# One signal per step from TensorE in a pipelined expert loop, and another order of ScalarE's copies

## The chip, the cores and the metric

The kernel runs on one core of one Trainium2 chip. Its engines work side by side, each with an instruction stream of its own: TensorE (PE; PEld is its weight load), VectorE (DVE), ScalarE (ACT), GpSimd (POOL) and SyncE (SP, which here issues DMAs). They meet through semaphores: an instruction raises one when it ends, and another engine waits until it has reached a number. The metric is the time of one execution on the device, in microseconds, lower is better.

## What is computed

The reference is two layers in sequence, each an attention-like mixer and a feed-forward part with layer norms, on 2048 rows of 128 numbers. The part in question is the first layer's routed feed-forward: 64 experts, each row goes to 8 of them, and each expert is a small gated network:

```
def _mlp(x, gw, uw, dw):
    return jax.nn.silu(x @ gw.T) * (x @ uw.T) @ dw.T
rw = _route(x, gate_w, gate_bias)                       # 8 of 64 experts per row, with weights
expert_out = jax.vmap(lambda gw_, uw_, dw_: _mlp(x, gw_, uw_, dw_))(Wg, Wu, Wd)
routed = jnp.einsum('eth,te->th', expert_out, rw)
shared = _mlp(x, Sg, Su, Sd)
```

The inner width is 88. After it comes attention with 16 heads on the four sequences, then a three-stage network with weights of plus and minus one.

## The kernel before

The first 128 rows go through all experts densely. For the other 15 tiles of 128 rows, GpSimd scatters each row to a buffer in HBM (`xd`), sorted by expert, in blocks of 128 rows that belong to one expert each; results come back through another buffer (`od`), from where rows are fetched and summed with their weights.

The **pair loop** goes over these blocks two at a time. There are `NPAIR` = 128 pairs, of which the first `SKIP` = 4 are left out, so 124 run. It is software-pipelined by hand: step `s` does four things on TensorE, for four different pairs, in this order (function `pe_pair`, lines 1594 to 1628):

- `down` (L1604): the second product of pair s - 6, from `hmT`, into PSUM bank 6 or 7;
- the transposes of `hm` (L1612) of pair s - 4, into bank 4 or 5;
- the gate and up products (L1617) of pair s - 2, from `xbT`, into bank 2 or 3;
- the transposes of the fetched rows `xin` (L1627) of pair s, into bank 0 or 1.

Each of the four is two matrix operations, and each pair of banks alternates with the step. ScalarE (`act_pair`, L721) copies the result out (`ob`, which is part of `big`, L731), copies `hmT` (L737), and makes Silu of the gate (`sg`, L741). VectorE (`dve_pair`, L1143) multiplies Silu with the up half (`hm`, L1148) and then copies `xbT` (L1152); in its free time it works out weights (L1132 to L1141) and, in steps 80 to 127, adds up fetched result rows (L1169). The order in each engine's stream is the order of the code, and an instruction that waits holds what stands behind it on its engine.

What TensorE waits for in step s: `th_copied` (the `hmT` copy made in step s - 2), `acc_done` (the result copy of step s - 2, whose bank `down` writes again), `hm_ready` and `x_copied` (made by VectorE in step s - 2), and `ld`, the DMA of the rows. Before the change it raises four semaphores a step: `d_ready`, `th_ready`, `gu_ready`, `xt_ready`, each with the last matrix operation of its group.

Steps 0 to 15 and 112 to 133 are written out in the code; steps 16 to 111 are 12 bodies of a hardware loop, 8 steps each, so it turns 11 times. At the start of a body TensorE loads twelve expert numbers into registers (`load_ids`), and four more in three of the steps; the addresses of the weights come from them.

In steps 116, 118 and 120 TensorE does work for the following attention between `down` and the `hm` transposes: the transposes of a normalised sequence (L1661), the q product and the k product (L1667), into the bank of the previous step's result (lines 1669 to 1685: `beside` waits for that result's copy, and the next step's `down` waits in `beside_copied` until the extra work is copied out). ScalarE copies them out behind `beside(s)` in `act_pair` (L754 for x; L762 and L763 for q and k each). In steps 112 and 113 it also fills a piece of `arena` (L769). VectorE splits q in step 120 and k in step 122 into three parts (L1182, L1186, L1188), while GpSimd sums a tile of rows (L570 to L573). SP's stream then has, in this order: the stores of quads 2 and 3 of the last body but one (`quad_out`, a quad being two pairs; the second waits for the result copy of step 125), the writes of the q and k parts to HBM (`write_parts`, L322), the loads of the first head group from there (`load_stack`, L335), two more stores, and the signal `stack_ready` (L340). For that signal TensorE waits in step 130, before the first score product (`max_scores`, L1712), whose maxima VectorE takes (L1226).

Of the kernel before, what the change touches and what calls it, by code (L numbers as in the profile page):

```python
# [11 lines left out]
P = 128  # L12
ALU = mybir.AluOpType
ACT = mybir.ActivationFunctionType
# [18 lines left out]
def build(nc, x, layer_in, layer_state, w_out, b_out,  # L33
# [4 lines left out]
    NT = T // P  # L38
# [4 lines left out]
    I2 = w_gu.shape[2]  # L43
    I = I2 // 2
    KI = INNER_ROWS
# [4 lines left out]
    TILES = (NT // 2 - DENSE, NT // 2)  # L50
# [3 lines left out]
    BLOCKS = [-(-n // BODY) * BODY for n in NEEDED]  # L54
    LEFT_OUT = (BLOCKS[0] - NEEDED[0]) // 4 * 4
    QSKIP, SKIP = LEFT_OUT // 4, LEFT_OUT // 2
# [4 lines left out]
    NPAIR = NB // 2  # L61
# [5 lines left out]
    GU, TH, DN = 2, 4, 6  # L67
# [59 lines left out]
    with ExitStack() as ctx:  # L127
# [3 lines left out]
        def sem(name):  # L131
            return ctx.enter_context(nc.semaphore(name))
# [151 lines left out]
        s_sc = [[sem(f"s_sc{f}{r}") for r in range(AHEAD_ROWS[f])] for f in range(2)]  # L284
        g_in = [sem(f"g_in{r}") for r in range(TOP_K)]
        rows_back, comb, summed, s_wk = sem("rows_back"), sem("comb"), sem("summed"), sem("s_wk")
        xt_ready, x_copied, s_sh = sem("xt_ready"), sem("x_copied"), sem("s_sh")
        gu_ready, sg_ready, hm_ready = sem("gu_ready"), sem("sg_ready"), sem("hm_ready")
        th_ready, th_copied, d_ready, acc_done = sem("th_ready"), sem("th_copied"), sem("d_ready"), sem("acc_done")
        dg_ready, dsg_ready, dhm_ready = sem("dg_ready"), sem("dsg_ready"), sem("dhm_ready")  # L290
# [52 lines left out]
        def _(sp):  # L343
# [42 lines left out]
            QUADS = [n // 4 for n in BLOCKS]  # L386

            def quad_in(r, body, src, at):
                sp.wait_ge(xt_ready, body * 8 + (2 * r + 2))
                sp.dma_start(xin[:, r], src[:, bass.ds(at, 1)].rearrange("p a j m -> p (a j) m")).then_inc(ld[r], 16)  # L390

            def quad_out(r, body, dst, at):
# [37 lines left out]
                quad_out(r + 2, sum(BODIES) - 2, oq[1], QUADS[1] - 6 + r)  # L430
            for o in range(2):
                write_parts(sp, 0, o)
            sp.wait_ge(d_ready, NT + (BLOCKS[0] + untouched * TILES[1]) // 2)
            for o in range(2):
                load_stack(sp, 0, o)
            for r in range(4):
                if r == 2:
                    stacked(sp, 0)
                quad_out(r, sum(BODIES) - 1, oq[1], QUADS[1] - 4 + r)
            sp.wait_ge(d_ready, NT + NPAIR)  # L440
            for o in range(2):
                load_stack(sp, 1, o)
            stacked(sp, 1)
# [197 lines left out]
        def _(act):  # L641
# [79 lines left out]
            def act_pair(s, u, earlier=0, beside=None):  # L721

                static = isinstance(s, int)
                if not static or DN + SKIP <= s:
                    quad, part = (u - DN) // 2 % 4, (u - DN) % 2
                    if part == 0 and (not static or s >= DN + 8):

                        act.wait_ge(stq[quad], 16 * ((s - DN) // 8) if static else earlier * 16 + (32 if u >= DN else 16))
                    act.wait_ge(d_ready, s + (NT - DN + 1))  # L730
                    act.activation(ob[:, quad, 2 * part:2 * part + 2], ps[:, 6 + (u - DN) % 2, 0:2 * M].rearrange("p (a m) -> p a m", a=2),  # L731
                                   ACT.Copy).then_inc(acc_done, 1)
                if beside is not None:
                    beside(s)
                if not static or TH + SKIP <= s < NPAIR + TH:
                    act.wait_ge(th_ready, s + (NT - TH + 1))
                    act.activation(hmT[0:KI, (u - TH) % 2], ps[0:KI, 4 + (u - TH) % 2, 0:2 * P].rearrange("p (a i) -> p a i", a=2),  # L737
                                   ACT.Copy).then_inc(th_copied, 1)
                if not static or GU + SKIP <= s < NPAIR + GU:
                    act.wait_ge(gu_ready, s + (NT - GU + 1))  # L740
                    act.activation(sg[:, (u - GU) % 2], ps[:, 2 + (u - GU) % 2, 0:2 * I2].rearrange("p (a i) -> p a i", a=2)[:, :, 0:I],  # L741
                                   ACT.Silu).then_inc(sg_ready, 1)

            for s0 in (0, 8):
                for u in range(8):
# [27 lines left out]
            act.wait_ge(s_wa, 16 * 9)  # L773
            act.wait_ge(s_below, 1)
            act.wait_ge(s_under, 1)
            act.wait_ge(d_ready, NT + (BLOCKS[0] + untouched * TILES[1]) // 2)
            def beside(s):

                what, b = WITH_PAIRS.get(s, ("", 0))
# [109 lines left out]
        def _(v):  # L889
# [253 lines left out]
            def dve_pair(s, u):  # L1143

                static = isinstance(s, int)
                if not static or GU + SKIP <= s < NPAIR + GU:
                    v.wait_ge(sg_ready, s + (NT - GU + 1))
                    v.tensor_tensor(hm[:, (u - GU) % 2, :, 0:I], sg[:, (u - GU) % 2],  # L1148
                                    ps[:, 2 + (u - GU) % 2, 0:2 * I2].rearrange("p (a i) -> p a i", a=2)[:, :, I:I2], ALU.mult).then_inc(hm_ready, 1)
                if not static or SKIP <= s < NPAIR:  # L1150
                    v.wait_ge(xt_ready, s + 1)
                    v.tensor_copy(xbT[:, u % 2], ps[:, u % 2, 0:2 * P].rearrange("p (a m) -> p a m", a=2)).then_inc(x_copied, 1)  # L1152

            def dve_body(t, s0, back=None):
# [260 lines left out]
        @block.tensor  # L1415
        def _(pe):
            pe.wait_ge(s_idf, 16)
            pe.sem_inc(xt_ready, SKIP)

            def turn(k, src):  # L1420

# [172 lines left out]
            def pe_pair(s, u, expert, load=None, beside=None, copied=None):  # L1594

                static = isinstance(s, int)
                if not static or DN + SKIP <= s:
                    pe.wait_ge(th_copied, s + (NT - DN + 1))
                    pe.wait_ge(acc_done, s - (DN - 1))  # L1600
                    if copied is not None:
                        copied(s - 1)
                    for a in range(2):
                        ins = pe.matmul(ps[:, 6 + (u - DN) % 2, M * a:M * a + M], hmT[0:KI, (u - DN) % 2, a],  # L1604
                                        wd_s[0:KI, bass.ds(expert(2 * (u - DN) + a), 1), :].rearrange("p a n -> p (a n)"), start=True, stop=True)
                    ins.then_inc(d_ready, 1)
                if beside is not None:
                    beside(s)
                if not static or TH + SKIP <= s < NPAIR + TH:
                    pe.wait_ge(hm_ready, s + (NT - TH + 1))  # L1610
                    for a in range(2):
                        ins = pe.transpose(ps[0:KI, 4 + (u - TH) % 2, P * a:P * a + P], hm[:, (u - TH) % 2, a], idf[:])  # L1612
                    ins.then_inc(th_ready, 1)
                if not static or GU + SKIP <= s < NPAIR + GU:
                    pe.wait_ge(x_copied, s - (GU - 1))
                    for a in range(2):
                        ins = pe.matmul(ps[:, 2 + (u - GU) % 2, I2 * a:I2 * a + I2], xbT[:, (u - GU) % 2, a],  # L1617
                                        wgu_s[:, bass.ds(expert(2 * (u - GU) + a), 1), :].rearrange("p a n -> p (a n)"), start=True, stop=True)
                    ins.then_inc(gu_ready, 1)
                if load is not None:  # L1620
                    load()
                if not static or SKIP <= s < NPAIR:
                    quad, part = u // 2, u % 2
                    if part == 0:
                        pe.wait_ge(ld[quad], 16 * (s // 8) + 16 if static else s // 8 * 16 + 16)
                    for a in range(2):
                        ins = pe.transpose(ps[:, u % 2, P * a:P * a + P], xin[:, quad, 2 * part + a], idf[:])  # L1627
                    ins.then_inc(xt_ready, 1)

            def pe_pairs(first, s0, pairs, beside=None, copied=None, last=None):  # L1630

# [341 lines left out]
```

## Time and profile before

| | |
|---|---|
| median of 3 runs | 655.8 us (653.91 to 658.35) |
| the profiled execution | 651.9 us; span 650.2 us from its first to its last instruction |
| TensorE, mean granted clock | 0.970 of full speed |
| busy, share of the span | PE 583.6 us (90%), PEld 366.3 (56%), DVE 479.9 (74%), ACT 399.9 (62%), POOL 372.3 (57%) |
| chain that ended last, by engine | PE 62%, DVE 18%, POOL 10%, issue 5%, ACT 4%, DMA 2% |
| pair loop, from the first row transpose to the last `down` | about 131.7 to 329.0 us |

The spans are of one execution. Times of single rows count from its first instruction. The recorded end of a matrix operation is modelled and reaches into the next one, so successive starts, not durations, tell how long one takes.

### The profile page before, as it was taken

To read this page: it belongs to the slowest core of one execution; us is meant where nothing else is said; L and a number is where in the kernel's file an instruction comes from. 1 tells how busy PE (TensorE), PEld (TensorE's weight loads), DVE (VectorE), ACT (ScalarE), POOL (GpSimd) and SP (SyncE) were. 2 spreads that over 40 slices of the span, in tenths; PEclk is the share of its full clock that TensorE was granted. 3 is DMA by queue.
4 is the path that set the end of the run, shared out by engine and by line. 5 is a ranking of instruction groups with operands and counts; after the bars stand their busy time and mean duration, and the time that the engine had idled before them with its cause. 6 is when DMAs were issued, how large, how long until landed. Compare 5 with 4: busy or idle time off the path is not lost.

```text
span 650.2 us, 13130 instructions
## 1 busy us (share of the span) xinstructions
PE 583.6 (90%) x3712; PEld 366.3 (56%) x3713; DVE 479.9 (74%) x1238; ACT 399.9 (62%) x900; POOL 372.3 (57%) x401
## 2 busy tenths in 40 slices
PE   4957898999999999998868999799999999898994
PEld 2435666789999999997732333233332334344542
DVE  4887563655666557776888888698878886779886
ACT  3613544456666666667496777477777777875641
POOL 5107777777777467757447777876573000145552
PEclk9868899999999999999996999899999999999998
DMA  9999891268777688886553443144122100000001
GB/s 264 409 311 248 313 311 53 86 191 230 222 221 220 180 211 221 227 223 162 165 144 80 134 129 70 35 135 106 39 91 87 39 1 2 2 1 1 17 17 33
DMA packets 98716, 91.52 MB, mean 141 GB/s; under 512 B 9872, under 2 KB 83696, under 8 KB 97776
## 3 DMA queue, kind: packets, MB, share of 16 engines
q1 hardware_dynamic: 90704, 75.01, 38.8%
q0 software_dynamic: 7680, 15.74, 9.1%
q8 instruction: 21, 0.34, 0.2%
q10 hardware_dynamic: 288, 0.23, 0.2%
q14 instruction: 23, 0.19, 0.1%
HBM read 45.14 MB, written 45.61 MB: 140 GB/s over the span
## 4 chain that ended last, share of the span: by engine, by line
PE 62%; DVE 18%; POOL 10%; issue 5%; ACT 4%; DMA 2%; POOLq 0%; DVEq 0%; ACTq 0%
PE ps L1617 11%; PE ps L1604 8%; PE ps L1732 6%; PE ps L1722 6%; PE ps L1712 4%; PE ps L1612 4%; PE ps L1627 4%; DVE mx L1226 4%; POOL arena L558 3%; PE ps L1531 3%; PE ps L1526 3%; DVE arena L1344 2%; DVE st L900 2%; DVE xt L910 2%; PE ps L1546 1%
## 5 line engine op out<-in xcount | busy, mean ns | idle before, releaser
L1226 DVE TENSOR_REDUCE mx<-ps 128x2 f32<-128x1024 f32 x128 | 150.8, 1218 | 30.2 <-PE ps L1712 29.5
L803 ACT ACTIVATE big<-ps 128x512 f32<-128x512 f32 x256 | 141.2, 598 | 41.8 <-PE ps L1722 39.1
L542 POOL DMA_INDIRECT xd<-xt,idx x120 | 120.8, 1007 | 38.8 <-issue 35.8
L1617 PE MATMUL ps<-arena,xbT 128*128 x496 | 94.9, 314 | 0.0
L558 POOL DMA_INDIRECT big<-od,idx x72 | 71.4, 991 | 35.5 <-issue 19.9
L1722 PE MATMUL ps<-arena 128*128 128x512 bf16 (+1 forms) x256 | 86.4, 391 | 5.3 <-ACT big L803 4.4
L1148 DVE TENSOR_TENSOR hm<-sg,ps 128x176 f32<-128x176 f32 x124 | 41.8, 337 | 63.3 <-ACT sg L741 62.4
L1712 PE MATMUL ps<-arena 125*128 125x512 bf16 (+1 forms) x256 | 70.8, 390 | 9.4 <-DVE mx L1226 9.2
L1604 PE MATMUL ps<-arena,hmT 96*128 x496 | 77.1, 278 | 1.1 <-ACT hmT L737 1.1
L731 ACT ACTIVATE big<-ps 128x256 f32<-128x256 f32 x124 | 47.5, 383 | 47.3 <-PE ps L1604 46.4
L1617 PEld LDWEIGHTS ps<-arena,xbT 128*128 128x128 f32 x496 | 74.1, 190 | 1.0 <-issue 0.9
L1722 PEld LDWEIGHTS ps<-arena 128*128 128x128 bf16 (+1 forms) x256 | 20.7, 97 | 85.9 <-ACT big L803 43.2
L1732 PE MATMUL ps<-big,keep 128*32 128x512 f32 x512 | 69.0, 611 | 0.0
L1604 PEld LDWEIGHTS ps<-arena,hmT 96*128 96x128 f32 x496 | 65.3, 191 | 3.7 <-issue 2.0
L558 POOL DMA_INDIRECT arena<-od,idx x48 | 46.5, 970 | 30.6 <-DMA od<-big 14.5
L486 POOL TENSOR_SCALAR rstd<-mv 128x4 f32<-128x4 f32 x20 | 5.4, 271 | 92.7 <-DVE mv L903 92.6
L1794 PE MATMUL ps<-arena 128*128 128x512 bf16 x240 | 54.1, 380 | 2.3 <-DVE arena L1336 2.3
L741 ACT ACTIVATE sg<-ps 128x176 f32<-128x176 f32 x124 | 39.3, 317 | 21.7 <-PE ps L1617 17.3
L1152 DVE COPY xbT<-ps 128x256 f32<-128x256 f32 x124 | 51.8, 418 | 0.7 <-PE ps L1627 0.7
L1612 PE MATMUL ps<-idf,hm 128*96 128x128 f32 x248 | 47.7, 273 | 2.5 <-DVE hm L1148 2.5
L1712 PEld LDWEIGHTS ps<-arena 125*128 125x128 bf16 (+1 forms) x256 | 23.2, 98 | 45.7 <-DVE mx L1226 20.6
L1627 PE MATMUL ps<-idf,big 128*128 128x128 f32 x248 | 47.5, 273 | 0.9 <-issue 0.5
(222 smaller groups left out, 992.6 us busy)
## 6 DMA issues: line engine op xcount, KB each, us to landing
big<-xd SPq DMA_DIRECT2D x62, 256.0 KB
od<-big SPq DMA_DIRECT2D x62, 256.0 KB
arena<-scr SPq DMA_DIRECT2D x96, 96.0 KB
xd<-zeros SPq DMA_DIRECT2D x1, 8192.0 KB, 29.5
xd<-zeros SPq DMA_DIRECT2D x1, 7680.0 KB, 29.2
arena<-w_gu SPq DMA_DIRECT2D x4, 1408.0 KB, 23.8
arena<-w_d SPq DMA_DIRECT2D x4, 768.0 KB, 19.4
scr<-places SPq DMA_DIRECT2D x8, 384.0 KB, 2.7
```

The lines of the kernel that those rows point to most:

```text
L542: pool.indirect_dma_start(out=xd[f], out_offset=bass.IndirectOffsetOnAxis(ap=idx[:, t, k:k + 1], axis=0), in_=xt[:, t], in_offset=None).th ...
L558: pool.indirect_dma_start(out=slot[:, k], out_offset=None, in_=od[f], in_offset=bass.IndirectOffsetOnAxis(ap=idx[:, t, k:k + 1], axis=0)). ...
L803: act.activation(ering[:, HG * (mt % 2) + h], ps[:, 4 + h % 2, :], ACT.Exp, scale=SCALE).then_inc(exp_ready, 1)
L1226: v.tensor_reduce(mx[:, k, TB * h + 2 * a:TB * h + 2 * a + 2], ps[:, 2 * a:2 * a + 2, :], AX_X, ALU.max).then_inc(s1_free, 1)
L1604: ins = pe.matmul(ps[:, 6 + (u - DN) % 2, M * a:M * a + M], hmT[0:KI, (u - DN) % 2, a], wd_s[0:KI, bass.ds(expert(2 * (u - DN) + a), 1), : ...
L1612: ins = pe.transpose(ps[0:KI, 4 + (u - TH) % 2, P * a:P * a + P], hm[:, (u - TH) % 2, a], idf[:])
L1617: ins = pe.matmul(ps[:, 2 + (u - GU) % 2, I2 * a:I2 * a + I2], xbT[:, (u - GU) % 2, a], wgu_s[:, bass.ds(expert(2 * (u - GU) + a), 1), :]. ...
L1627: ins = pe.transpose(ps[:, u % 2, P * a:P * a + P], xin[:, quad, 2 * part + a], idf[:])
L1712: ins = pe.matmul(ps[:, c, :], flat(kst[0:KM, head(i, h), P * c:P * c + P]), flat(qst[0:KM, head(i, h), :]), start=True, stop=True)
L1722: pe.matmul(ps[:, 4 + h % 2, :], flat(qst[:, head(i, h), P * mt:P * mt + P]), flat(kst[:, head(i, h), :]), start=True, stop=True).then_inc ...
L1732: ins = pe.matmul(ps[32 * h:32 * h + 32, 6, :], vs[:, k, mt, h], ering[:, HG * (mt % 2) + h], start=(mt == 0), stop=(mt == TB - 1))
L1794: ins = pe.matmul(ps[:, n % FC, :], w, h1[b % 2][:, part, kk] if layer else xp[:, part, L * b:L * b + L], start=(kk == 0 and part == 0), s ...
```

## The change

TensorE raises one semaphore, `pair_step`, with the last matrix operation of a step, whichever group that is. ScalarE waits for it once, at the head of its step, and then copies `hmT`, makes Silu, and copies the result `ob` last, with `beside(s)` behind it as before. VectorE's `xbT` copy and SP's loads wait for `pair_step` where they waited for `xt_ready`; both are raised by the same operation in a full step. What SP and ScalarE waited for on `d_ready` they wait for on `pair_step` too.

```
# act_pair
+                if not static or GU + SKIP <= s:
+                    act.wait_ge(pair_step, s + 1)
+                if not static or TH + SKIP <= s < NPAIR + TH:
+                    act.activation(hmT[0:KI, (u - TH) % 2], ps[0:KI, 4 + (u - TH) % 2, 0:2 * P].rearrange("p (a i) -> p a i", a=2),
+                                   ACT.Copy).then_inc(th_copied, 1)
+                if not static or GU + SKIP <= s < NPAIR + GU:
+                    act.activation(sg[:, (u - GU) % 2], ps[:, 2 + (u - GU) % 2, 0:2 * I2].rearrange("p (a i) -> p a i", a=2)[:, :, 0:I],
+                                   ACT.Silu).then_inc(sg_ready, 1)
                 if not static or DN + SKIP <= s:
...
-                    act.wait_ge(d_ready, s + (NT - DN + 1))
                     act.activation(ob[:, quad, 2 * part:2 * part + 2], ps[:, 6 + (u - DN) % 2, 0:2 * M].rearrange("p (a m) -> p a m", a=2),
                                    ACT.Copy).then_inc(acc_done, 1)
                 if beside is not None:
                     beside(s)
-                if not static or TH + SKIP <= s < NPAIR + TH:
-                    act.wait_ge(th_ready, s + (NT - TH + 1))
-                    act.activation(hmT[0:KI, (u - TH) % 2], ...
-                if not static or GU + SKIP <= s < NPAIR + GU:
-                    act.wait_ge(gu_ready, s + (NT - GU + 1))
-                    act.activation(sg[:, (u - GU) % 2], ...
# dve_pair
-                    v.wait_ge(xt_ready, s + 1)
+                    v.wait_ge(pair_step, s + 1)
# pe_pair
-                    ins.then_inc(d_ready, 1)
...
-                    ins.then_inc(th_ready, 1)
...
-                    ins.then_inc(gu_ready, 1)
...
-                    ins.then_inc(xt_ready, 1)
+                if not static or SKIP <= s:
+                    ins.then_inc(pair_step, 1)
# sync: quad_in, and ahead of the loads of the first two head groups
-                sp.wait_ge(xt_ready, body * 8 + (2 * r + 2))
+                sp.wait_ge(pair_step, body * 8 + (2 * r + 2))
...
-            sp.wait_ge(d_ready, NT + (BLOCKS[0] + untouched * TILES[1]) // 2)
+            sp.wait_ge(pair_step, DN + (BLOCKS[0] + untouched * TILES[1]) // 2)
```

In ScalarE's stream, two steps inside the hardware loop stand like this before the change (`big` is the result copy, `stq2` the store that must have left its buffer):

```order
L731 ACTIVATE big<-ps 128x256 [waits d_ready,stq2]
L737 ACTIVATE hmT<-ps 96x256 [waits th_ready]
L740 REGISTER_ALU
L741 ACTIVATE sg<-ps 128x176 [waits gu_ready]
L731 ACTIVATE big<-ps 128x256 [waits d_ready]
L737 ACTIVATE hmT<-ps 96x256 [waits th_ready]
L740 REGISTER_ALU
L741 ACTIVATE sg<-ps 128x176 [waits gu_ready]
```

The same two steps after it, with the changed kernel's line numbers (728 is `hmT`, 731 Silu, 738 the result copy):

```order
L728 ACTIVATE hmT<-ps 96x256 [waits pair_step]
L731 ACTIVATE sg<-ps 128x176
L738 ACTIVATE big<-ps 128x256 [waits stq2]
L726 REGISTER_ALU
L728 ACTIVATE hmT<-ps 96x256 [waits pair_step]
L731 ACTIVATE sg<-ps 128x176
L738 ACTIVATE big<-ps 128x256
L726 REGISTER_ALU
```

The result copy has moved from first to last, and one wait at the head of a step stands in place of three.

ScalarE's stream in step 118, which has the two copies of the q product (762 and 763), before:

```order
L731 ACTIVATE big<-ps 128x256 [waits d_ready,stq0]
L762 ACTIVATE places<-ps,b_qk_s 128x512 [waits s_qk]
L763 ACTIVATE sc<-ps,b_qk_s 128x512
L737 ACTIVATE hmT<-ps 96x256 [waits th_ready]
L741 ACTIVATE sg<-ps 128x176 [waits gu_ready]
```

And after, where the q copies are lines 761 and 762:

```order
L728 ACTIVATE hmT<-ps 96x256 [waits pair_step]
L731 ACTIVATE sg<-ps 128x176
L738 ACTIVATE big<-ps 128x256 [waits stq0]
L761 ACTIVATE places<-ps,b_qk_s 128x512 [waits s_qk]
L762 ACTIVATE sc<-ps,b_qk_s 128x512
```

The two q copies stood second, ahead of `hmT` and Silu; now they stand behind all three copies and behind the wait for the step's end. TensorE's own order and waits are the same before and after; in the changed kernel, steps 118 and 119 read (1665 is the q product):

```order
L1604 MATMUL ps<-arena,hmT 128x128
L1665 MATMUL ps<-xT,w_qkv_s 128x512 [waits s_qks,s_trs,acc_done]
L1611 MATMUL ps<-idf,hm 96x128 [waits hm_ready]
L1611 MATMUL ps<-idf,hm 96x128
L1615 ISA [waits x_copied]
L1615 MATMUL ps<-arena,xbT 128x176
L1615 ISA
L1615 MATMUL ps<-arena,xbT 128x176
L1624 MATMUL ps<-idf,big 128x128 [waits ld3]
L1624 MATMUL ps<-idf,big 128x128
L1604 ISA [waits s_qks,acc_done,th_copied]
```

No row has moved here; the q product waits for `acc_done`, the result copy of step 117, and the `down` product of step 119 for `s_qks`, the second q copy.

## Rows read from the trace of the kernel before

**Rows 1.** Windows: stretch, us, busy PE, PEld, DVE, ACT, POOL, PEclk, DMA, GB/s

```profile
145.70:290.10 144.40, 144.40 (x1155) 142.06 (x1154) 94.60 (x271) 92.95 (x289) 102.84 (x100) 1.00 0.79 218
```

**Rows 2.** Timeline, one plain step: start us, us, engine, line, operation [idle]

```profile
151.61 0.61 PE L1604 MATMUL ps<-arena,hmT 96*128 x4
152.87 0.38 PE L1627 MATMUL ps<-idf,big 128*128 128x128 f32 x2
153.07 0.32 ACT L741 ACTIVATE sg<-ps 128x176 f32<-128x176 f32 x1
153.09 0.61 PE L1604 MATMUL ps<-arena,hmT 96*128 x4
153.42 0.34 DVE L1148 TENSOR_TENSOR hm<-sg,ps 128x176 f32<-128x176 f32 x1 [0.21 <-ACT sg L741]
153.68 0.42 DVE L1152 COPY xbT<-ps 128x256 f32<-128x256 f32 x1
```

**Rows 3.** Timeline of PE, the last two steps: two `down` products in a row

```profile
328.15 1.05 PE L1604 MATMUL ps<-arena,hmT 96*128 x8
```

**Rows 4.** Timeline of ACT in step 114: three copies back to back

```profile
295.19 0.37 ACT L737 ACTIVATE hmT<-ps 96x256 f32<-96x256 f32 x1
295.46 0.31 ACT L741 ACTIVATE sg<-ps 128x176 f32<-128x176 f32 x1
295.65 0.39 ACT L731 ACTIVATE big<-ps 128x256 f32<-128x256 f32 x1
```

**Rows 5.** Timelines of DVE and PE at the first and the last loop turn

```profile
155.17 0.42 DVE L1152 COPY xbT<-ps 128x256 f32<-128x256 f32 x1
157.67 0.71 PE L1604 MATMUL ps<-arena,hmT 96*128 x4
...
275.66 0.42 DVE L1152 COPY xbT<-ps 128x256 f32<-128x256 f32 x1
278.11 0.71 PE L1604 MATMUL ps<-arena,hmT 96*128 x4
```

**Rows 6.** Timelines of PE and ACT, steps 116 to 121

```profile
298.57 0.60 ACT L754 ACTIVATE xT<-ps 128x512 f32<-128x512 f32 x1 [1.46 <-PE ps L1661]
299.43 0.71 PE L1604 MATMUL ps<-arena,hmT 96*128 x4
301.46 1.02 PE L1667 MATMUL ps<-xT,w_qkv_s 128*128 128x512 f32 x2
302.52 0.69 ACT L762 ACTIVATE places<-ps,b_qk_s 128x512 bf16<-128x512 f32 x1 [0.42 <-PE ps L1667]
303.11 0.68 ACT L763 ACTIVATE sc<-ps,b_qk_s 128x512 f32<-128x512 f32 x1
304.04 0.71 PE L1604 MATMUL ps<-arena,hmT 96*128 x4 [0.53 <-ACT hmT L737]
...
308.74 0.71 PE L1604 MATMUL ps<-arena,hmT 96*128 x4 [0.53 <-ACT hmT L737]
```

**Rows 7.** Timelines of DVE (step 120) and PE (step 125)

```profile
309.30 0.42 DVE L1152 COPY xbT<-ps 128x256 f32<-128x256 f32 x1
...
309.89 0.69 DVE L1182 TENSOR_TENSOR ra<-sc,places 128x512 f32<-128x512 f32 x1
...
311.08 0.69 DVE L1188 TENSOR_TENSOR places<-ra,places 128x512 bf16<-128x512 f32 x1
...
318.43 0.42 PE L1612 MATMUL ps<-idf,hm 128*96 128x128 f32 x2 [1.65 <-DVE hm L1148]
...
320.35 0.71 PE L1604 MATMUL ps<-arena,hmT 96*128 x4
```

**Rows 8.** ACT, PE, DVE: step 125's result copy, first score product, maxima

```profile
316.82 0.38 ACT L731 ACTIVATE big<-ps 128x256 f32<-128x256 f32 x1 [0.35 <-PE ps L1604]
...
326.62 0.60 PE L1712 MATMUL ps<-arena 125*128 125x512 bf16 x2
327.25 9.31 DVE L1226 TENSOR_REDUCE mx<-ps 128x2 f32<-128x1024 f32 x8 [0.41 <-PE ps L1712]
```

More of the change, by code:

```diff
@@ L286, in build @@
         rows_back, comb, summed, s_wk = sem("rows_back"), sem("comb"), sem("summed"), sem("s_wk")
-        xt_ready, x_copied, s_sh = sem("xt_ready"), sem("x_copied"), sem("s_sh")
+        pair_step, x_copied, s_sh = sem("pair_step"), sem("x_copied"), sem("s_sh")
         gu_ready, sg_ready, hm_ready = sem("gu_ready"), sem("sg_ready"), sem("hm_ready")
@@ L439, in _ @@
                 quad_out(r, sum(BODIES) - 1, oq[1], QUADS[1] - 4 + r)
-            sp.wait_ge(d_ready, NT + NPAIR)
+            sp.wait_ge(pair_step, DN + NPAIR)
             for o in range(2):
@@ L734, in act_pair @@
                     beside(s)
-                if not static or TH + SKIP <= s < NPAIR + TH:
-                    act.wait_ge(th_ready, s + (NT - TH + 1))
-                    act.activation(hmT[0:KI, (u - TH) % 2], ps[0:KI, 4 + (u - TH) % 2, 0:2 * P].rearrange("p (a i) -> p a i", a=2),
-                                   ACT.Copy).then_inc(th_copied, 1)
-                if not static or GU + SKIP <= s < NPAIR + GU:
-                    act.wait_ge(gu_ready, s + (NT - GU + 1))
-                    act.activation(sg[:, (u - GU) % 2], ps[:, 2 + (u - GU) % 2, 0:2 * I2].rearrange("p (a i) -> p a i", a=2)[:, :, 0:I],
-                                   ACT.Silu).then_inc(sg_ready, 1)
             for s0 in (0, 8):
@@ L775, in _ @@
             act.wait_ge(s_under, 1)
-            act.wait_ge(d_ready, NT + (BLOCKS[0] + untouched * TILES[1]) // 2)
+            act.wait_ge(pair_step, DN + (BLOCKS[0] + untouched * TILES[1]) // 2)
             def beside(s):
@@ L1417, in _ @@
             pe.wait_ge(s_idf, 16)
-            pe.sem_inc(xt_ready, SKIP)
+            pe.sem_inc(pair_step, SKIP)
             def turn(k, src):
@@ L1597, in pe_pair @@
                 static = isinstance(s, int)
+                ins = None
                 if not static or DN + SKIP <= s:
```

## The prediction

> **What bounds the kernel now.** I read the windows of the pair loop first, then one step of it as a timeline of TensorE (PE), ScalarE (ACT) and VectorE (DVE), then the turns of the loop, then the irregular end. In the steady stretch PE is busy 144.40 of 144.40 us at granted clock 1.00 (2.4 GHz), while DVE and ACT are busy for about 94 us each [rows 1]. So PE bounds this stage, and a step lasts 153.09 - 151.61 = 1.48 us [rows 2]. Call the end of a step E: the moment its two row transposes are issued and the next step's first product starts, here 153.09. A change here is worth what it takes from PE's 1.48 us, or what it makes PE wait.
>
> **Change, part 1: three signals of four go.** That is 3 x 124 = 372 increments. Two `down` products in a row, with a signal between them, last 1.05 us as recorded, and one lasts 0.61 us: the second adds 0.44 us [rows 2, 3]. Four passes of 0.11 make the same 0.44, so the signal between the two does not show to 0.01 us. Bounds: 0 to 372 x 0.01 = 3.7 us gained; I take 0, the value that the rows are nearest to. (The recorded end of an operation thus reaches 0.61 - 0.44, some 0.17 us, into the next one.)
>
> By the Trainium skill (TensorE: Matmul & The Clock Gate, "The cost: per-tile semaphore tail") increments on completion of packed matmuls serialize at about 26.3 ns each. By that, an estimate, 372 fewer would give back 9.8 us; the rows here do not show such a tail between successive products.
>
> **Part 2: signals come later, and ScalarE's order turns.** Before, the Silu copy starts as soon as the gate products end, 0.20 us after they do: transposes start at 152.87, Silu at 153.07, which is 0.02 before E. DVE's `hm` product follows at 153.42 and its `xbT` copy at 153.68, that is E + 0.59 [rows 2]. After the change ACT hears of nothing before E. With the same 0.20 us, `hmT` starts at E + 0.20. Back to back, Silu follows 0.27 later and the result copy 0.19 after that [rows 4]: E + 0.47 and E + 0.66. The result copy lasts 0.39, so it ends at E + 1.05. Silu lasts 0.32; 0.03 later DVE starts `hm` (E + 0.82), and 0.26 after that `xbT` (E + 1.08), 0.49 later than now, ending at E + 1.50.
>
> Does a plain step still fit? Step s waits for what ACT and DVE make of step s - 2, so it starts at E + 1.48. From the end of a copy on ACT (303.11 + 0.68 = 303.79) to PE's first matmul behind it (304.04) takes 0.25 us [rows 6]. The `down` product may start at E + 1.05 + 0.25 = E + 1.30: 0.18 spare. Its `hm` transposes come 0.45 into the step, at E + 1.93, against `hm` at E + 1.16; the gate products at E + 2.15, against `xbT` at E + 1.50. A plain step costs 0, hidden behind the step between; if ACT's three copies take 0.18 longer than summed, that cover is gone.
>
> **Part 3: the turn of the loop.** After each eight steps PE must branch and fetch twelve expert numbers. In its stream both stand behind the gate products of the body's last step (L1617), and these wait for the `xbT` copy that DVE makes after the last step but two. I read the turn as a path from that copy's end. At the first of the loop's 11 turns `xbT` ends at 155.59 and the next body's first product starts at 157.67, 2.08 later; at the last it is 276.08 and 278.11, 2.03 [rows 5]. From the first to the last turn are 120.44 us for ten bodies, 12.04 each, where eight plain steps make 8 x 1.48 = 11.84: each turn already loses some 0.2, so it has no spare time left. An `xbT` 0.49 later moves the turn by 0.49: 11 x 0.49 = 5.4 us. The bound below is 0, if the turn is set by branch and fetch alone and not by that wait. The four joints between bodies written out have a fetch and no branch; each costs 0 to 0.49, two of them lie in steady work, and I take 0.25 each: 0.5. The loop's first steps, where Silu is 0.2 later and little is queued, add 0.1.
>
> **Part 4: the extra work near the end.** In steps 116, 118 and 120 (step = 8 x body + place) PE puts a transpose, the q product and the k product between `down` and `hm`. They go to the bank of the previous step's result, so they wait for ACT's result copy, now its last. ACT copies them out behind its three copies, and PE's next `down` waits for that.
> Step 116 ends as before, at 299.43 [rows 6] (ACT's two fills in steps 112 and 113 delay DVE a little; left out). Its copy starts 0.27 after the result copy (the spacing of back-to-back copies), E + 0.93, and lasts 0.60; with 0.25 PE resumes at E + 1.78 = 301.21. Step 117 lasts 1.58, as now from 299.43 to 301.01 (301.46 less the 0.45 of `down`): 302.79. Step 118: `down`, then q waits until the result copy of 117, at + 1.05 + 0.25 = 1.30; q takes 1.02 - 0.17 = 0.85; transposes, gate and rows take the other 1.03 of a step. That is 3.18. Then ACT: E + 0.93, two copies of 0.59 (spacing: 302.52 to 303.11) and 0.68, and 0.25 to PE: 2.45. So 5.63 us where it now takes 304.04 - 301.01 = 3.03. Step 119: 1.58; step 120: 5.63. PE starts step 121 at 302.79 + 5.63 + 1.58 + 5.63 = 315.63 against 308.74: 6.9 later.
> Part of it comes back. Steps 124 and 125 now stand still because DVE is busy with the splitting of q and k while GpSimd sums rows; in the new order only one split, of step 122, delays PE. With 1.58 + 3 x 1.48 step 125 starts at 321.7. Step 122 ends at 318.7; `xbT` comes 1.08 later, the split 0.59 behind that (309.30 to 309.89), at 320.4, and it takes 1.9 (to 311.08 + 0.69 = 311.77) [rows 7]. So `hm` of step 123 starts at 322.3 and ends 0.34 later, at 322.65, 0.5 after PE wants it (321.7 + 0.45); from there to the next step it took 320.35 - 318.43 = 1.92 [rows 7], 1.6 taken as the stall is shorter: 324.3 against 320.35, 4.0 later.
> What is late next is SP's queue. The store of quad 3 waits for the result copy of step 125; behind it in that queue stand the writes of the q and k parts, the loads of the first head group from them, and the signal for which PE's first score product waits (step 130). Now that copy ends at 317.20 and the score product runs at 326.62, 9.42 later [rows 8]. PE reaches it without a recorded wait, so 9.42 is the upper bound of the chain; two DMA landings lie in it, so I keep it. The copy of step 125 no longer runs ahead of the stalled step: it ends at 324.3 + 1.05 = 325.35, and the score product runs at 334.8, **8.1 us** later; the lower bound, where the chain fits, is 4.0. Nothing after it hides this: DVE's maxima start on that product and then run for 9.31 us [rows 8], and the last results, whose stores GpSimd's fetch awaits, come behind it in PE's order.
>
> **Sum** against the profiled execution (651.9 us; span 650.2 and 1.7 around it): 0 + 5.4 + 0.5 + 0.1 + 8.1 = 14.1, so 666.0. That execution is 3.9 under the median of the three runs, 655.8; added to the median: 669.9, say **670 us**, slower by 2.1%.
>
> **Rivals.**
> *A: every plain step waits.* The 0.18 spare is all that a step has; if the chain from E to `down` is 0.3 longer, each of 96 steady steps loses 0.12: 11.5 more, 681. For it: three copies in one gap; against: each piece is a row.
> *B: the turn is set by the fetch alone.* Then part 3 gives nothing: 670 - 5.4 = 664. For it: all is periodic here, so a constant 2.03 cannot tell which of two things sets the turn; against: at the first turn `xbT` came no earlier and the product followed at the same distance, 2.08.
> *C: SP's chain and the copies fit.* If the score chain is shorter than 9.42 by 4 and q and k wait only for what they wait for now, the end costs about 0 to 1: 655.8 + 6 = 662, within 1%.
> *D, not slower: signals cost PE time, at the end of each of the four groups.* To cancel 14.1 us each of 372 must cost 38 ns; the rows allow 10, that is 3.7 us and, were all the new waits hidden, 652; to end faster by 1% with the waits hidden, 18 ns. For it: the rows show products in a row at one place only. By the rule of the Trainium skill cited in part 1, an estimate, the time would be 655.8 - 9.8 = 646.
>
> **Numbers.** Forecast 0.68, A 0.10, B 0.10, C 0.06, D 0.06. Range 661 to 679: it reaches down past B to C, up to near A, and takes in the bounds of part 3 (0 to 7) and part 4 (4 to 9). The three runs span 653.91 to 658.35, so about 1% can be told from no change. Slower by over 1%: forecast 0.68, A 0.10 and 0.08 of B, 0.86; same: C 0.06, 0.02 of B and 0.02 of D, 0.10; faster: the other 0.04 of D.
>
> **What would show it.** Right: the `down` product at a turn some 0.5 later after the row transposes, plain steps still 1.48; `hmT`, Silu, result copy back to back after each step; waits of PE before L1604 of 1.8 us once and 2.5 us twice and of 0.8 us before each of q and k; PE waiting some 4 us before the first L1712. Wrong: plain steps over 1.5 (A), turns unchanged (B), the first score product under 5 us later than steps before it make it (C), or plain steps under 1.47 (D).

## The result, and the profile of the changed kernel

The changed kernel takes 674.9 us (median of 10 runs, 673.92 to 677.65) where the kernel before takes 655.6 on the same chip (10 runs, 651.43 to 659.25): ratio 1.029 [1.026, 1.032], 19 us slower. The forecast was 670, slower, with a range of 661 to 679. The profiled execution has a span of 673.8 us, 23.6 more than that of before. That one lay 3.7 us under its kernel's median, so some 4 us of these 23.6 are spread between executions; the rest of this text splits the 23.6.

The page of the changed kernel, engines and the three groups that grew most around the edit. Line numbers are the changed kernel's, 1 to 3 less than before: 1604 is `down` in both, 728 `hmT`, 731 Silu, 738 the result copy, 1147 `hm`, 1151 `xbT`, 1615 the gate products, 1624 the row transposes:

```profile
PE 593.4 (88%) x3712; PEld 370.0 (55%) x3713; DVE 480.1 (71%) x1238; ACT 386.6 (57%) x900; POOL 369.0 (55%) x401
...
L728 ACT ACTIVATE hmT<-ps 96x256 f32<-96x256 f32 x124 | 47.0, 379 | 104.0 <-PE ps L1624 99.0
...
L1604 PE MATMUL ps<-arena,hmT 96*128 x496 | 79.2, 283 | 17.6 <-ACT hmT L728 8.8
...
L1604 PEld LDWEIGHTS ps<-arena,hmT 96*128 96x128 f32 x496 | 66.5, 194 | 22.8 <-issue 22.4
```

and `down` on the page of the kernel before:

```profile
L1604 PE MATMUL ps<-arena,hmT 96*128 x496 | 77.1, 278 | 1.1 <-ACT hmT L737 1.1
```

TensorE, which had no idle time in the steady stretch [rows 1], now stands still 17.6 us ahead of `down` over the whole kernel (1.1 before). The weight load ahead of it shows another releaser: "issue", 22.4 us in which the weight load waited for nothing that the profile shows, its own instruction stream being what is left. That is the first hint that the copy named beside the matmul (`hmT`, 8.8) is not the whole story.

Where in the kernel it went, by TensorE's starts of `down` (steps 15 and 16, then the last two steps of a body of the loop and the first of the next; the last row opens step 112):

```profile
144.73 0.61 PE L1604 MATMUL ps<-arena,hmT 96*128 x4
147.08 0.71 PE L1604 MATMUL ps<-arena,hmT 96*128 x4 [0.70 <-ACT hmT L728]
...
182.08 0.61 PE L1604 MATMUL ps<-arena,hmT 96*128 x4
...
183.56 0.61 PE L1604 MATMUL ps<-arena,hmT 96*128 x4
...
185.96 0.37 PE L1604 MATMUL ps<-arena,hmT 96*128 x1 [0.75 <-ACT hmT L728]
...
302.09 0.71 PE L1604 MATMUL ps<-arena,hmT 96*128 x4 [0.54 <-ACT hmT L728]
```

and the kernel before at the same four steps (15, then the last step of a body, the first of the next, and 112):

```profile
144.19 0.61 PE L1604 MATMUL ps<-arena,hmT 96*128 x4
...
180.21 0.61 PE L1604 MATMUL ps<-arena,hmT 96*128 x4
...
181.77 0.48 PE L1604 MATMUL ps<-arena,hmT 96*128 x2
...
290.08 0.61 PE L1604 MATMUL ps<-arena,hmT 96*128 x4
```

A plain step is 183.56 - 182.08 = 1.48 us in the changed kernel, as in [rows 2]. A joint between two bodies of eight steps is 2.40 (183.56 to 185.96), where before it was 1.56 (180.21 to 181.77). The stretch from step 15 to step 112, with its 13 joints, grew from 145.89 to 157.36 us: +11.5, that is 0.88 for each joint. The split of the 23.6:

| stretch | before | after | more | forecast |
|---|---|---|---|---|
| up to step 15 | 144.19 | 144.73 | 0.5 | 0.1 |
| steps 15 to 112, 13 joints | 145.89 | 157.36 | 11.5 | 5.9 |
| steps 112 to 121 | 18.66 | 27.37 | 8.7 | 6.9 |
| step 121 to first score product | 17.88 | 18.29 | 0.4 | 1.2 |
| from there to the end | 323.58 | 326.05 | 2.5 | 0 |

The rows of the end, for steps 116 to 130 (1659 and 1665 are the extra transpose and the q and k products, 753 and 762 their copies, 1710 the score product, L340 SP's signal that the scores' operands are loaded):

```profile
308.98 0.71 PE L1604 MATMUL ps<-arena,hmT 96*128 x4
...
313.89 0.71 PE L1604 MATMUL ps<-arena,hmT 96*128 x4 [1.64 <-ACT xT L753]
315.47 0.61 PE L1604 MATMUL ps<-arena,hmT 96*128 x4
316.58 1.13 PE L1665 MATMUL ps<-xT,w_qkv_s 128*128 128x512 f32 x2 [0.50 <-ACT big L738]
...
321.18 0.79 PE L1604 MATMUL ps<-arena,hmT 96*128 x4 [2.44 <-ACT sc L762]
...
323.80 1.06 PE L1604 MATMUL ps<-arena,hmT 96*128 x4
...
329.46 0.71 PE L1604 MATMUL ps<-arena,hmT 96*128 x4 [2.30 <-ACT sc L762]
...
347.75 0.61 PE L1710 MATMUL ps<-arena 125*128 125x512 bf16 x2 [2.19 <-SPq L340]
```

These answer to [rows 6, 8]: step 118 takes 321.18 - 315.47 = 5.71 us and step 120 5.66 (3.03 and 3.11 before), and the waits are for the copies that now stand last in ScalarE's step.

### The profile page after: what moved, and what is told of

Its sections match the earlier page's. It is cut to its first block, busy times and chain, and to the rows that moved or that the text cites. A ratio compares the mean times of both kernels' runs of the same rounds, so it can differ in the third digit from the quotient of the medians.

```text
span 673.8 us, 13035 instructions
## 1 busy us (share of the span) xinstructions
PE 593.4 (88%) x3712; PEld 370.0 (55%) x3713; DVE 480.1 (71%) x1238; ACT 386.6 (57%) x900; POOL 369.0 (55%) x401
## 4 chain that ended last, share of the span: by engine, by line
PE 60%; DVE 16%; POOL 9%; issue 6%; ACT 5%; DMA 3%; SPq 0%; POOLq 0%; DVEq 0%; ACTq 0%
PE ps L1615 10%; PE ps L1604 8%; PE ps L1720 6%; PE ps L1730 6%; PE ps L1710 4%; PE ps L1624 4%; PE ps L1611 4%; DVE mx L1225 3%; POOL arena L558 3%; PE ps L1530 3%; PE ps L1525 3%; DVE arena L1343 2%; DVE st L899 2%; DVE xt L909 1%; PE ps L1545 1%
## 5 line engine op out<-in xcount | busy, mean ns | idle before, releaser
L542 POOL DMA_INDIRECT xd<-xt,idx x120 | 118.5, 988 | 38.8 <-issue 35.7
L728 ACT ACTIVATE hmT<-ps 96x256 f32<-96x256 f32 x124 | 47.0, 379 | 104.0 <-PE ps L1624 99.0
L1604 PE MATMUL ps<-arena,hmT 96*128 x496 | 79.2, 283 | 17.6 <-ACT hmT L728 8.8
L1710 PE MATMUL ps<-arena 125*128 125x512 bf16 (+1 forms) x256 | 73.9, 404 | 11.0 <-DVE mx L1225 8.4
L1604 PEld LDWEIGHTS ps<-arena,hmT 96*128 96x128 f32 x496 | 66.5, 194 | 22.8 <-issue 22.4
```

The source lines that it names most:

```text
L542: pool.indirect_dma_start(out=xd[f], out_offset=bass.IndirectOffsetOnAxis(ap=idx[:, t, k:k + 1], axis=0), in_=xt[:, t], in_offset=None).th ...
L1710: ins = pe.matmul(ps[:, c, :], flat(kst[0:KM, head(i, h), P * c:P * c + P]), flat(qst[0:KM, head(i, h), :]), start=True, stop=True)
```

## Experiments: which half of the change

Both halves of the change were run alone. Ratios here and below are to the kernel before on the same chip.

**ScalarE's new order, four signals.** The kernel before, with this in ScalarE's step:

```diff
+    act.wait_ge(th_ready, ...); hmT copy
+    act.wait_ge(gu_ready, ...); Silu
     act.wait_ge(d_ready, ...); result copy
     beside(s)
-    act.wait_ge(th_ready, ...); hmT copy
-    act.wait_ge(gu_ready, ...); Silu
```

> The kernel before with its four signals a step; only ScalarE's order is that of the changed kernel (hmT, Silu, result copy, the work beside the steps). Theory: hmT and Silu wait for nothing that is late, so plain steps stay 1.485 and joints near 1.57; only the three copies beside steps 116, 118 and 120 start behind Silu, about 1.2 us later each: +3 to +4 us, 657 to 660 us against 655.6 of before. Rival (the order is what costs the 19 us): about 670 us or more.

Measured: 664.95 us, ratio 1.018 [1.013, 1.023], 12 us more. Neither theory gave this size. Plain steps stayed at 1.48, but the joints took 1.9 to 2.1 (why is seen below: the store of a quad follows the result copy, and its fetches took 1.1 to 1.5 us), and steps 116, 118 and 120 took 4.4 to 4.8 us.

**One signal, ScalarE's old order.** The changed kernel, with the result copy (and the work beside the steps) moved back ahead of `hmT` and Silu:

> One signal a step as in the changed kernel, but ScalarE in its old order (result copy, hmT, Silu). Theory: everything of ScalarE starts at the signal, and hmT now ends 0.39 us later than in the changed kernel, more than the 0.18 us that a plain step had to spare, so every plain step grows by about 0.2 us (1.48 to 1.69), some 105 x 0.2 = 21 us, and the joints by another 0.39 each (5 us): about 700 us. Rival (the signals' count is what matters and ScalarE's order is free): 675 us.

Measured: 675.61 us, ratio 1.034 [1.029, 1.038], the same as the whole change. The theory's 700 is refuted: plain steps took between 1.48 and 1.61, most of them 1.48 to 1.52. I had set `hmT`'s lateness against the 0.18 us of spare time, but that belonged to the last of the three copies, and `hmT` is here the second. The rival's number came out, but not for its reason, since the order is not free: the order alone costs 12 us and the signal alone 23 (the kernel before took 652.9 beside these two), both together 19. The two losses don't add up, as both fall on the joints (1.9 to 2.1 us with the order alone, 2.1 to 2.5 with the signal alone, 2.2 to 2.6 with both) and on steps 116 to 120.

## Experiments: the end

**Four signals from step 112 on**, one signal before that. In the written-out steps each group raises its own semaphore again, and ScalarE takes the result copy first:

```diff
+    if static and s >= EARLY: ins.then_inc(late_d, 1)    # behind down
+    if static and s >= EARLY: ins.then_inc(late_th, 1)   # behind the hm transposes
+    if static and s >= EARLY: ins.then_inc(late_gu, 1)   # behind the gate products
...
+    if static and s >= EARLY:
+        late_pair(s, u, beside)     # result copy, beside, hmT, Silu
+        return
```

> The changed kernel up to step 111; the written-out steps from 112 on have the signals and ScalarE's order of the kernel before (down, hm transposes and gate each signal for themselves; result copy and the copies beside come first). Theory: what the change lost in steps 112 to 133 comes back, 9 to 10 us (steps 118 and 120 from 5.7 to 3.0 us, their neighbours, and the wait for the loaded scores), and the joints up to step 112 stay: 664 to 666 us. Rival (the end is late only because it starts late, as its transfers hide the rest): at most 3 us back, 672 us or more.

Measured: 666.28 us, ratio 1.019 [1.015, 1.024], an interval below that of the changed kernel. In its profile the same steps read (1628 is its `down`):

```profile
311.42 0.71 PE L1628 MATMUL ps<-arena,hmT 96*128 x4
...
313.00 0.61 PE L1628 MATMUL ps<-arena,hmT 96*128 x4
...
316.03 0.71 PE L1628 MATMUL ps<-arena,hmT 96*128 x4 [0.53 <-ACT hmT L735]
...
317.61 0.69 PE L1628 MATMUL ps<-arena,hmT 96*128 x4
...
320.73 0.48 PE L1628 MATMUL ps<-arena,hmT 96*128 x2 [0.53 <-ACT hmT L735]
```

Steps 118 and 120 are back at 3.03 and 3.12 and step 119 at 1.58; the wait of 0.53 is that of [rows 6]. Steps 112 to 121 take 18.75 us again (18.66 before, 27.37 in the changed kernel), so the loss in them is shown to come from what the change did there. This run takes back both halves of the change at once. Alone, each half costs time there too: steps 116, 118 and 120 took 4.4 to 4.8 us with the new order alone and 4.8 to 5.4 with the one signal alone, against 3.0 to 3.4 before and 4.9 to 5.7 with both.

## Experiments: the joints

The forecast said that a joint grows because the gate products wait for a later `xbT`. The first test makes `xbT` early again.

**`xbT` ahead of `hm` in the changed kernel.**

```diff
+    v.wait_ge(pair_step, s + 1)
+    v.tensor_copy(xbT[...], ...)
     v.wait_ge(sg_ready, ...)
     v.tensor_tensor(hm[...], ...)
-    v.wait_ge(pair_step, s + 1)
-    v.tensor_copy(xbT[...], ...)
```

> The changed kernel, but VectorE copies the transposed rows (xbT) ahead of the product hm in each step. Theory (the joints between bodies of 8 steps wait for xbT, which the change made late): the gate products pass about 0.48 us earlier at each joint, because then only hm holds them (ready 1.1 us behind the signal in place of 1.58), so the joints fall from 2.40 to about 1.92 us, 13 x 0.48 = 6 us less in all: 668 to 669 us. Rival (the joint's length is the branch and the fetch of 12 expert numbers, whatever xbT does): joints stay at 2.40 us and the time at 675.

Measured: 674.38 us, ratio 1.031 [1.026, 1.036]: nothing was gained. The copy ran early and the joint stayed as it was:

```profile
182.31 0.42 DVE L1147 COPY xbT<-ps 128x256 f32<-128x256 f32 x1 [0.53 <-PE ps L1624]
182.78 0.38 ACT L738 ACTIVATE big<-ps 128x256 f32<-128x256 f32 x1
...
183.59 0.61 PE L1604 MATMUL ps<-arena,hmT 96*128 x4
...
186.04 0.37 PE L1604 MATMUL ps<-arena,hmT 96*128 x1 [0.80 <-ACT hmT L728]
```

`xbT` ends at 182.73, 0.86 ahead of the next `down`, where in the changed kernel it ended just behind it (183.57 and 183.56), and the joint is still 2.45. My theory fell here in its choice of the wait; the rival (branch and fetch set it whatever the copies do) stood.

```profile
L1600 PEldq EVENT_SEMAPHORE  x1: 51/51/51, 183.2 to 183.2; - x1
...
L1615 PEldq FUSED_REGOPS  x1: 51/51/51, 183.7 to 183.7; - x1
...
L1634 PEldq TENSOR_LOAD <-tab x1: 1152/1152/1152, 184.4 to 184.4; - x1
```

and ScalarE, VectorE and SP beside them (394 is the store of a finished quad):

```profile
182.75 0.38 ACT L738 ACTIVATE big<-ps 128x256 f32<-128x256 f32 x1
...
183.15 0.42 DVE L1151 COPY xbT<-ps 128x256 f32<-128x256 f32 x1
...
183.31 0.39 SPq L394 DMA_DIRECT2D od<-big  x1
```

The result copy ends at 183.13 and line 1600 passes at 183.2; 0.5 us of address work later the stream is at line 1615, 183.7, by when `xbT` has ended (183.57). With `xbT` early, line 1600 passes at its old place and line 1615 at the same 0.49 us behind it. So in the changed kernel the result copy, which the change put last, holds the stream, and not `xbT`, which merely ends at nearly the same time. That explains why `xbT` alone gave nothing. The Trainium skill (Perfetto Trace Analysis, "Sequencer-only Instruction (DRAIN, etc)") says that such an instruction waits for its semaphore in the sequencer, which takes up the next instruction only afterwards; the trace agrees: line 1600 passes 0.04 us behind the end of the copy that it waits for, and line 1615 comes only after it. At the same joint before, the two rows and the fetch are

```profile
L1617 PEldq FUSED_REGOPS  x1: 51/51/51, 179.8 to 179.8; - x1
...
L1636 PEldq TENSOR_LOAD <-tab x1: 849/849/849, 180.5 to 180.5; - x1
```

Against the start of the body's last `down` (180.21 before, 183.56 after) the gate wait is passed 0.4 us before it, and now 0.1 behind it: about 0.5 later. But the fetch also lasts 1.15 in place of 0.85, another 0.30. Together 0.8, the growth of this joint (0.84).

**Both copies early: result copied first, and `xbT` ahead of `hm`.** The old order of ScalarE's copies and the last edit together, on the changed kernel:

> The changed kernel with both copies that TensorE's sequencer waits for ahead of a joint made early: ScalarE copies the result first (as before the change), and VectorE copies the rows (xbT) ahead of hm. Theory (before the branch the sequencer passes, one after the other, the waits for the result copy, hmT and xbT of the step two before; in the changed kernel the result copy is the late one, 1.1 us behind the signal, and with the old order xbT was, 1.9 us behind it, so that undoing one of them alone brought nothing): now hmT is the last, about 0.8 us behind the signal, the gate products' wait is passed some 0.45 us earlier, and the joints fall from 2.40 to 1.9 or 2.0 us: 13 x 0.45 = 6 us less, 668 to 669 us. Rival (the joint's length is branch and fetch, whatever the copies do): 2.40 us and 675 us again.

Measured: 669.26 us, ratio 1.024 [1.018, 1.030], an interval that still overlaps that of the changed kernel (1.026 to 1.032). What the trace shows is clearer: the joints fell to between 1.9 and 2.5, and the stretch from step 15 to step 112 from 157.36 to 154.90 us. That is less than expected, for two reasons that the trace shows. The fetch grew further, to 1.28 at the joint below, and the next wait in the stream took over: Silu is now ScalarE's last copy, so `hm` is late:

```profile
180.56 0.39 SPq L394 DMA_DIRECT2D od<-big  x1
180.90 0.34 DVE L1150 TENSOR_TENSOR hm<-sg,ps 128x176 f32<-128x176 f32 x1 [0.46 <-ACT sg L740]
```

`hm` ends at 181.24 and the gate's address instruction follows:

```profile
L1615 PEldq FUSED_REGOPS  x1: 51/51/51, 181.3 to 181.3; - x1
...
L1634 PEldq TENSOR_LOAD <-tab x1: 1283/1283/1283, 182.1 to 182.1; - x1
```

**Why the fetch is longer.** In the changed kernel the store of a finished quad is issued at 183.31, 1.1 us ahead of the fetch; before, it was issued at 178.45, 2.1 us ahead. A store takes a median 2.5 us from issue to landing in the changed kernel. The next two runs change only the wait of the stores, by one step, once in each kernel (SP issues a load behind each store, so the loads move along):

```diff
-    sp.wait_ge(acc_done, body * 8 + (2 * r + 4))
+    sp.wait_ge(acc_done, body * 8 + (2 * r + 4 + 1))    # in the loop
     sp.dma_start(dst[...], ob[:, r]).then_inc(stq[r], 16)
```

In the changed kernel:

> The changed kernel, but in the loop each store of a finished quad waits for one more result copy, so it is issued one step (1.48 us) later. Theory: the fetch of 12 expert numbers at a joint takes 1.15 us in place of the 0.85 of before because in the changed kernel it runs under a store that was issued about 1.1 us ahead of it; with the store behind the fetch it takes about 0.85 again, and the joints fall from 2.40 to about 2.10 us: 13 x 0.3 = 4 us less, 671 us. Rival (the fetch is longer for another reason: PE's own work beside it, or the loads): it stays at 1.15 us, and the time at 675.

In the kernel before:

> The kernel before with its stores in the loop one step later, nothing else. Theory (a store under way makes the fetch of 12 expert numbers longer): the store is now issued 0.6 us ahead of the fetch, where it was 2.1 us ahead, so the fetch grows from 0.85 to between 1.0 and 1.15 us and the joints from 1.56 to between 1.7 and 1.9 us: 11 x 0.15 to 0.3 = 2 to 3.5 us more, 657 to 659 us. Rival (the fetch is as long as the rest of the new order makes it, whatever the stores do): 0.85 us and 655.6 us, no change.

Measured: 671.19 us, ratio 1.026 [1.020, 1.033], for the first, whose interval still overlaps that of the changed kernel; and 659.11, ratio 1.005 [1.002, 1.009], for the second. The fetches decide it. All fetches between 155 and 290 us, of four and of twelve numbers together, as least/median/longest ns; kernel before:

```profile
L1636 PEldq TENSOR_LOAD <-tab x45: 331/338/856, 156.4 to 288.8; - x45
```

the kernel before with its stores a step later:

```profile
L1636 PEldq TENSOR_LOAD <-tab x44: 331/337/1434, 155.1 to 289.2; - x44
```

the changed kernel:

```profile
L1634 PEldq TENSOR_LOAD <-tab x42: 334/535/1285, 155.2 to 287.8; - x42
```

and the changed kernel with its stores a step later, all of them and one at a joint:

```profile
L1634 PEldq TENSOR_LOAD <-tab x43: 332/341/1132, 154.7 to 287.4; - x43
...
L1634 PEldq TENSOR_LOAD <-tab x1: 852/852/852, 183.4 to 183.4; - x1
```

With the store moved behind the fetch (issued at 183.78, fetch at 183.4), the fetch is back at 0.85 and the joint at 2.09 in most bodies. With the store moved to 0.5 us ahead of the fetch in the kernel before, the fetch takes 1.41 and the joint about 2.05 where it took 1.56. At one joint of that run the store came only behind the fetch (fetch at 230.5, store issued at 231.24, the one ahead of it at 228.27): there the fetch took 0.85 and the joint 1.53.

Store and load are told apart by their DMA packets, 512 of 512 bytes each, the store's first. In the kernel before, the store's packets run from 179.4 to 180.4, over before the fetch starts (180.55); the load's run from 180.6 to 181.9, beside the whole fetch, and it takes 0.85. With its stores a step later, the store's packets run from 180.7 to 181.8, beside a fetch of 1.41 (180.34 to 181.75), and the load's start only at 181.9. In the changed kernel the store's run from 184.27 to 185.25, beside a fetch of 1.15 (from 184.43). So it is the store whose data move beside the fetch that makes it longer, in either kernel, and not the load. By which path the two meet isn't shown.

**All three mends**: result first and `xbT` ahead of `hm`, stores a step later, four signals from step 112 on; one signal a step stays in steps 0 to 111.

> The changed kernel with the three mends together: the result copied first and xbT ahead of hm (5.6 us in their own run), the stores one step later (3.7 us), and four signals from step 112 on (8.6 us). One signal a step stays in steps 0 to 111. Theory (the three places are separate and hold all of the loss): 674.9 - 17.9 = 657 us, within 2 us of the kernel before (655 to 656), joints of 1.9 to 2.1 us and steps 116, 118 and 120 of 3.0 to 3.4 us. Rival (they mend the same wait twice, or something else in the single signal costs time in every step): 662 us or more.

Measured: 659.71 us, ratio 1.008 [1.004, 1.012]. That is 5.1 us above the kernel before on the same chip: 14 of the 19 us are back, not all. What is left stands in the trace: its joints are about 1.97 with a fetch of 0.85, and the stretch from step 15 to step 112 takes 151.10 us where before it took 145.89, so the 13 joints still lose 5.2. A joint of it (1174 is `hm`, 1628 `down`):

```profile
182.21 0.34 DVE L1174 TENSOR_TENSOR hm<-sg,ps 128x176 f32<-128x176 f32 x1 [0.47 <-ACT sg L764]
...
182.60 0.61 PE L1628 MATMUL ps<-arena,hmT 96*128 x4
...
184.56 0.71 PE L1628 MATMUL ps<-arena,hmT 96*128 x4 [0.31 <-issue]
```

Here `hm`, behind Silu, is the late one (it ends at 182.55; the gate's address instruction follows at 182.6). With one signal the three copies of ScalarE all start behind the step's end and take 0.85 us in a row (182.28 to 183.13 in the changed kernel), and one of them must be last: the orders run here moved the wait from one copy to another.

**A faster version.** The kernel before needs `xbT` early for the same reason: it is the wait that is passed last ahead of its branch.

> The kernel before, with xbT copied ahead of hm, and no other edit. Theory: there the gate products' wait for xbT is the one that is late ahead of a branch (it is passed about 0.6 us after the sequencer comes to it), so the branch and the fetch start up to 0.5 us earlier and the joints fall from 1.56 and 1.58 us to 1.48 each: 11 x 0.18 = 2 us less, 653 to 654 us against 655.6. Rival (the branch and the fetch alone set the joint): no change.

Measured: 651.82 us (12 runs), ratio 0.995 [0.993, 0.998]: 3 us faster than before, the fastest kernel of this study. One of its joints:

```profile
181.58 0.61 PE L1604 MATMUL ps<-arena,hmT 96*128 x4
...
183.06 0.67 PE L1604 MATMUL ps<-arena,hmT 96*128 x4
```

1.48 us, a plain step: the branch and the fetch are hidden. The joints explain only a part of the 3 us: in the trace the stretch from step 15 to step 112 takes 144.76 us in place of 145.89, so 1.1 us less (the 2 us of the expectation came from 0.18 a joint, where 1.57 less 1.48 is 0.09). The two profiled executions both took 651.9 us; where the rest of the difference between the medians comes from isn't shown.

## Why the prediction was right, and where it was off

**Part 1, signals at 0: held.** With one signal or with four, a plain step is 1.48 us. Increments at 26.3 ns each, the figure for packed matmuls that the forecast cited from the Trainium skill (TensorE: Matmul & The Clock Gate, "The cost: per-tile semaphore tail"), would by an estimate from it make the step 1.41; the trace shows no such gain between successive products. Rival D falls.

**Part 2, the chain behind the signal: held to 0.02 us.** With E at 182.08, `xbT` starts at 183.15 (E + 1.07, forecast 1.08) and the result copy at 182.75, ending at E + 1.05 as forecast. Plain steps hide it, so rival A falls.

**Part 3: right place, wrong size.** The step was "An `xbT` 0.49 later moves the turn by 0.49: 11 x 0.49 = 5.4 us", with 0.25 for each written-out joint. The stretch lost 11.5. Three things were off. The wait named is not the one that holds: I read the path from `xbT` in the kernel before, where that wait is the last to pass, and didn't follow the other waits of TensorE's stream through the new order. In the changed kernel the result copy holds the stream, and mending `xbT` alone gave nothing; that the gate's wait still passes about 0.5 later, as forecast, is a coincidence. The fetch was taken as a constant, and it is 0.3 us longer because the change also moved the stores in time, which SP issues on the result copy; this is shown in both directions. And the joints without a branch lose nearly as much as the others, where half was assumed: the one into the loop takes 147.08 - 144.73 = 2.35 us (1.48 before), the one out of it 2.19 (1.49 before). Rival B (branch and fetch alone) was wrong for the copies, as the faster version and the mended joints show, but right in that the fetch had a price of its own. The forecast's bound for this part was 7 us, and 11.5 lies outside it; that the total came out inside the range is in part luck, as the range was drawn wide for the rivals.

**Part 4: the two big terms held.** Steps 118 and 120 were forecast at 5.63 us and took 5.71 and 5.66. Steps 112 to 121 lost 8.7 and not 6.9, and two terms had been left out: 0.9 in steps 114 and 115, where ScalarE's two fills of 1.05 us each, named but taken as nothing, now stand ahead of the next step's copies; and step 119, 2.62 us in place of 1.58. In that one the granted clock was low (windows: busy PE, PEld, DVE, ACT, POOL, PEclk):

```profile
316.00:322.00 6.00, 3.06 (x17) 2.18 (x17) 2.46 (x7) 2.65 (x8) 4.48 (x6) 0.97 0.55 139
322.00:326.00 4.00, 3.91 (x15) 3.00 (x14) 1.35 (x3) 0.86 (x3) 2.19 (x2) 0.61 0.13 33
326.00:330.00 4.00, 1.70 (x13) 1.46 (x12) 2.69 (x7) 2.00 (x5) 3.68 (x5) 1.00 0.46 130
```

TensorE was busy 3.06 of the 6 us of step 118 with its wait of 2.44, and then worked at a granted clock of 0.61, so mostly at 1.2 GHz; in the kernel before it had 1.00 throughout steps 112 to 121. With the four signals back, step 119 took 1.58. Not every such wait was followed by the lower clock: behind that of step 120 (2.30 us, the last line) the clock stayed at 1.00, as it did up to 348 us. The SP chain was forecast as a wait of some 4 us in front of the first score product; the wait recorded is 2.19, and the product came 9.1 us later relative to step 112 (8.7 + 0.4) against 8.1. So rival C falls, while the wait was about half the size.

**Not in the sum: 2.5 us behind the loop.** There the granted clock is again lower at first (0.66 to 0.77 between 348 and 380 us, after the wait for SP); before it was 0.74 between 340 and 360 and 0.99 from there to the end. Whether all 2.5 are the clock or the spread of the two executions wasn't separated.

In all, a forecast loss of 14.1 us stands against 19.3 between the medians and 23.6 between the two profiled executions; the joints are most of the difference.

## What to carry to other kernels

In this kernel the shared signal cost nothing where the work behind it had a step to spare (plain steps stayed at 1.48 us), and its whole delay where a consumer needed it within the step; look for those places (loop joints, extra work, the last steps) before merging signals. Where TensorE's stream branches or fetches registers, follow each wait of that stream in order, not the one that is late today: once one is mended the next takes over. And when an edit moves the event on which a DMA is issued, ask what that DMA will now run beside.

## What was not expected of the hardware

At the 13 joints between steps 15 and 112, over all runs shown here, a fetch of twelve numbers into TensorE's registers took 0.85 to 0.96 us where the last 256 KB store had been issued 2 us or more ahead of it, 1.1 to 1.6 us where it had been issued 0.5 to 1.3 us ahead, and 0.85 to 1.4 us where it lay between these two (178.45, 180.5 and 0.85 in the kernel before; 183.31, 184.4 and 1.15 in the changed kernel; 179.81, 180.3 and 1.41 in the kernel before with later stores: store, fetch, its length). And the half-idle stretch behind step 118's wait was followed by work at the lower clock: that stall cost its own length and 1.0 us more in the step after it, while a like one two steps later did not.
